# Attention scores in 32-row tiles, with the maxima turned on VectorE

### What is the reference?

```python
def attn(x, qkv_w, qkv_b, proj_w, proj_b):          # x: (16, 512, 128), H = 16, D = 8
    q, k, v = jnp.moveaxis((x @ qkv_w + qkv_b).reshape(b, n, 3, H, D), 2, 0)
    a = jax.nn.softmax(jnp.einsum('bnhd,bmhd->bhnm', q, k) * D ** -0.5, axis=-1)
    return jnp.einsum('bhnm,bmhd->bnhd', a, v).reshape(b, n, c) @ proj_w + proj_b

def ffn(x):                                          # each lin is x @ w.T * s
    h = silu(lin(x, w1)) * lin(x, w2)
    h = gelu(lin(h, h1)); h = gelu(lin(h, h2))
    return lin(h, w3)

x = x + layernorm(attn(layernorm(x)))
x = x + layernorm(ffn(layernorm(x)))
```

### Which lines change?

Each head now has a row tile of its own, 32 rows high: 24 rows of split products and two rows for the maximum (high and low part). `qk_rows` holds queries and keys of a group in the same 32 rows; the zeros are gone, and the ones come from one fill of the whole tile. Two transposed scores (heads 0 and 1, later 2 and 3) are issued back to back, and behind them two plain scores of the other two heads, then two fills. VectorE turns the maxima of a group with one transpose of 32-wide blocks, and they go by one DMA to a buffer in HBM and by two more into `qk_rows`. The lead of the plain scores is eight quarters instead of six; q and k get buffers of their own (`q_full`, `k_full`) and are made in slots 12 and 14 instead of 12 and 24; the four maxima fills are gone, with their copies on ScalarE.

```diff
-QROWS = 3 * 4 * D
-MROWS = 8
+HROWS = 32
+QROWS = 3 * D
+MROWS = 2
-LEAD = 6
+LEAD = 8
+SCORED = (2, 3, 0, 1)
...
-        k_rows = sb("k_rows", [P, H, N], F32R)
-        q_rows = sb("q_rows", [P, G, N], F32R)
+        qk_rows = sb("qk_rows", [P, G, 2, N], F32R)
...
             def move_kq(j, g):
...
-                sp.dma_start(q_rows[0:QROWS, g, :].bitcast(F32), q_split[32 * g:32 * g + 32].bitcast(F32)).then_inc(kq_moved[g], 16)
                 for i in range(4):
                     h = 4 * g + i
-                    sp.dma_start(k_rows[24 * i:24 * i + 24, h, :].bitcast(F32), k_split[D * h:D * h + D].bitcast(F32)).then_inc(kq_moved[g], 16)
+                    sp.dma_start(qk_rows[HROWS * i:HROWS * i + QROWS, g, :, :].bitcast(F32),
+                                 qk_split[D * h:D * h + D].bitcast(F32)).then_inc(kq_moved[g], 16)
+
+            def write_max(j, g):
...
+                sp.dma_start(max_lines[g % 2].rearrange("h (k c n) -> c (h k) n", k=NT, n=HROWS), max_turned[:, g % 2, :]).then_inc(max_written, 16)
+
+            def move_max(j, g):
...
+                wait_apart(sp, (max_written, 16 * (4 * j + g + 1)))
+                lines = max_lines[g % 2].rearrange("(i m) n -> i m n", m=MROWS)
+                for m in range(MROWS):
+                    sp.dma_start(qk_rows[QROWS + m::HROWS, g, 0, :].bitcast(F32), lines[:, m, :]).then_inc(max_moved[g], 16)
...
             def transposed_scores(b, t, i):
...
                 wait(pe, exp_done, n + 1 - {53: 2, 54: 4, 55: 2, 56: 4}.get(u, 3))
-                nc.tensor.matmul(sT_ps[:, sT_bank(u), :], k_rows[0:QROWS + MROWS, h, P * kt:P * kt + P],
-                                 q_rows[0:QROWS + MROWS, g, :], start=True, stop=True).then_inc(sT_done, 1)
+                rows = slice(HROWS * i, HROWS * i + QROWS + MROWS)
+                nc.tensor.matmul(sT_ps[:, sT_bank(u), :], qk_rows[rows, g, 1, P * kt:P * kt + P],
+                                 qk_rows[rows, g, 0, :], start=True, stop=True).then_inc(sT_done, 1)
...
-                wait(pe, max_done, 64 * j + 16 * g + 4 * qt + i - 1)
-                nc.tensor.matmul(s_ps[:, i % 2, :], q_rows[0:QROWS, g, P * qt:P * qt + P],
-                                 k_rows[0:QROWS, 4 * g + i, :], start=True, stop=True).then_inc(s_done, 1)
+                wait(pe, max_done, 64 * j + 16 * g + 4 * qt + place - 1)
+                i = SCORED[place]
+                rows = slice(HROWS * i, HROWS * i + QROWS)
+                nc.tensor.matmul(s_ps[:, place % 2, :], qk_rows[rows, g, 0, P * qt:P * qt + P],
+                                 qk_rows[rows, g, 1, :], start=True, stop=True).then_inc(s_done, 1)
...
             def body(b):
                 for t in range(QUARTERS):
-                    for i in range(4):
-                        if valid(b):
-                            transposed_scores(b, t, i)
-                        scores(b, t, i)
-                        fill(b, 4 * t + i)
+                    for pair in (0, 2):
+                        for i in (pair, pair + 1):
+                            if valid(b):
+                                transposed_scores(b, t, i)
+                        for place in (pair, pair + 1):
+                            scores(b, t, place)
+                        for i in (pair, pair + 1):
+                            fill(b, 4 * t + i)
                     outputs(b - 1 if t == 0 else b, (t - 1) % QUARTERS)
...
+                    wait_apart(dve, (max_split_done, 4 * j + g + 1), (max_moved[(g + 2) % G], 32 * (j + g // 2)))
+                    nc.vector.transpose(max_turned[:, g % 2, :], max_split[:, g % 2].rearrange("p i m k -> p (i m k)")).then_inc(max_turned_done, 1)
```

More of the change, by code:

```diff
@@ L152, in build @@
         xT = sb("xT", [P, 2, N], F32R)
-        q_split = sb("q_split", [P, 3, N], F32R)
-        k_split = sb("k_split", [P, 3, N], F32R)
+        q_full = sb("q_full", [P, N])
+        k_full = sb("k_full", [P, N])
+        qk_split = sb("qk_split", [P, 3, 2, N], F32R)
         v_tok = sb("v_tok", [P, NT, C])
-        maxes = sb("maxes", [P, 2, NT, 4])
-        max_split = sb("max_split", [P, 2, NT, MROWS])
+        maxes = sb("maxes", [P, 2, 4, NT])
+        max_split = sb("max_split", [P, 2, 4, MROWS, NT])
+        max_turned = sb("max_turned", [P, 2, HROWS])
+        max_lines = nc.dram_tensor("max_lines", (2, 4 * MROWS, N), F32, kind="Internal").ap()
         o_group = sb("o_group", [P, N])
@@ L205, in build @@
         max_split_done = sem("max_split_done")
+        max_turned_done = sem("max_turned_done")
+        max_written = sem("max_written")
+        max_moved = [sem(f"max_moved{g}") for g in range(G)]
         o_emptied = sem("o_emptied")
@@ L263, in wait_apart @@
                 ready.append((q, v))
-            eng.wait_ge(consts_pool, 5)
+            eng.wait_ge(consts_pool, 4)
             for q, v in ready:
@@ L298, in _ @@
             sp.dma_start(acts[:], h2_w.rearrange("(o p) i -> p o i", p=P)).then_inc(rows_loaded, 16)
-            sp.wait_ge(consts_pool, 5)
             sp.wait_ge(zeros_dve, 1)
             sp.wait_ge(zeros_pool, 1)
-            for i in range(4):
-                for row in (QROWS + i, QROWS + 4 + i):
-                    sp.dma_start(k_rows[row:row + 1].rearrange("p (g i) n -> p g i n", i=4)[:, :, i, :].bitcast(F32),
-                                 ones_row).then_inc(ones_placed, 16)
             def move_kq(j, g):
@@ L329, in body @@
                 move_kq(b, 3)
+                write_max(b, 1)
                 move_o(b - 1, 3)
+                move_max(b, 1)
                 if valid(b + 2) and (not isinstance(b, int) or b + 2 >= 1):
@@ L333, in body @@
                     sp.dma_start(x_in[:], xr[b + 2]).then_inc(x_in_loaded, 16)
+                write_max(b, 2)
+                if valid(b - 3):
+                    wait_apart(sp, (out_added, b - 2))
+                    sp.dma_start(outr[b - 3], y_out[:]).then_inc(out_stored, 16)
+                move_max(b, 2)
+                move_kq(b + 1, 0)
                 if valid(b):
@@ L336, in body @@
                     sp.dma_start(x_res[:], xr[b]).then_inc(x_res_loaded, 16)
[L337 to L340, removed]
+                move_kq(b + 1, 1)
+                write_max(b, 3)
                 move_o(b, 0)
-                for g in (1, 2):
-                    move_kq(b + 1, g)
-                    move_o(b, g)
+                move_max(b, 3)
+                move_o(b, 1)
+                move_kq(b + 1, 2)
+                write_max(b + 1, 0)
+                move_o(b, 2)
+                move_max(b + 1, 0)
             iterations(sp, body)
@@ L351, in _ @@
         def _(pe):
-            pe.wait_ge(consts_pool, 5)
+            pe.wait_ge(consts_pool, 4)
             pe.wait_ge(w_lo, 1)
@@ L358, in turn_weights @@
                     pe.wait_ge(rows_loaded, 16 * 5)
-                    for task in ("max3", "k"):
-                        wait(pe, emptied["act"], fill_count(0, task, "act"))
+                    wait(pe, emptied["act"], fill_count(0, "k", "act"))
+                    wait(pe, emptied["dve"], fill_count(0, "v", "dve"))
                 if n >= 2:
@@ L410, in fill @@
                     turn(b, "xT", lambda k: x_in[:, k, :])
-                if u in (12, 24) and valid(b + 1):
+                if u in (12, 14) and valid(b + 1):
                     wait(pe, xT_split, b + 2)
-                    a = u // 24
+                    a = u // 14
                     split_product(begin(b, "qk"[a]), [(lambda u: qkvp[:, u, C * a:C * a + C], lambda v: xT[:, v, :])]).then_inc(fill_done, 1)
[L415 to L423, removed]
                 if u == 16 and valid(b - 1):
@@ L467, in transposed_scores, with scores @@
             def transposed_scores(b, t, i):
-                g, kt, h, n = t // 4, t % 4, t // 4 * 4 + i, 64 * b + 4 * t + i
+                g, kt, n = t // 4, t % 4, 64 * b + 4 * t + i
                 if isinstance(b, int) and b == 0 and n == 0:
-                    pe.wait_ge(ones_placed, 16 * 8)
                     pe.wait_ge(zeros_dve, 2)
                 if kt == 0 and i == 0:
-                    at = (b - 1, "max0") if g == 0 else (b, f"max{g}")
-                    wait(pe, emptied["act"], fill_count(*at, "act"))
+                    wait(pe, max_moved[g], 32 * (b + 1))
                 u = 4 * t + i
                 wait(pe, exp_done, n + 1 - {53: 2, 54: 4, 55: 2, 56: 4}.get(u, 3))
-                nc.tensor.matmul(sT_ps[:, sT_bank(u), :], k_rows[0:QROWS + MROWS, h, P * kt:P * kt + P],
-                                 q_rows[0:QROWS + MROWS, g, :], start=True, stop=True).then_inc(sT_done, 1)
-            def scores(b, t, i):
+                rows = slice(HROWS * i, HROWS * i + QROWS + MROWS)
+                nc.tensor.matmul(sT_ps[:, sT_bank(u), :], qk_rows[rows, g, 1, P * kt:P * kt + P],
+                                 qk_rows[rows, g, 0, :], start=True, stop=True).then_inc(sT_done, 1)
+            def scores(b, t, place):
```

(51 more changed lines are left out.)

29 lines of the change are left out of this document (15 added, 14 removed).

### What did one profiled run look like?

The page is one execution under the profiler, slowest core; times in us unless marked ns, Lnnn a source line. Parts: engine busy times, 40 slices in busy tenths (PEclk is TensorE's granted clock), DMA queues, the critical chain, the costliest instruction groups (busy, mean ns, idle before and its releaser), DMA issues. The chain is left out here.

```text
span 1621.5 us, 24905 instructions
## 1 busy us (share of the span) xinstructions
PE 1471.1 (91%) x7100; PEld 910.5 (56%) x7100; DVE 1212.0 (75%) x2491; ACT 1021.5 (63%) x1642; POOL 479.0 (30%) x618
## 2 busy tenths in 40 slices
PE   3988999999999999999999999999999999998865
PEld 2444655665656566565656655565665656564543
DVE  4888778787878778687877868787787878777332
ACT  0545667676676767666666756667676666767432
POOL 3102223233333323333332323333232333312223
PEclk9999999999999999999999999999999999999977
DMA  5011102111110211111021111102111110100000
GB/s 132 17 37 31 35 20 43 23 40 24 35 29 19 49 23 39 25 38 21 19 49 23 39 23 35 26 19 49 23 39 26 41 25 24 34 15 20 14 1 13
DMA packets 52322, 50.06 MB, mean 31 GB/s; under 512 B 8720, under 2 KB 34704, under 8 KB 52272
## 3 DMA queue, kind: packets, MB, share of 16 engines
q1 hardware_dynamic: 52272, 49.45, 14.1%
HBM read 11.61 MB, written 4.19 MB: 10 GB/s over the span
## 5 line engine op out<-in xcount | busy, mean ns | idle before, releaser
L764 DVE TENSOR_REDUCE maxes<-s_ps 128x1 f32<-128x512 f32 x1024 | 693.4, 683 | 288.8 <-PE s_ps L489 285.1
L604 ACT ACTIVATE probs<-sT_ps 128x512 f32<-128x512 f32 x1024 | 592.7, 599 | 369.6 <-PE sT_ps L479 354.3
L479 PE MATMUL sT_ps<-q_rows,k_rows 104*128 104x512 f32 x1024 | 442.4, 432 | 13.5 <-ACT probs L604 13.5
L489 PE MATMUL s_ps<-k_rows,q_rows 96*128 96x512 f32 x1024 | 423.0, 415 | 21.5 <-DVE maxes L764 15.0
L479 PEld LDWEIGHTS sT_ps<-q_rows,k_rows 104*128 104x128 f32 x1024 | 195.5, 191 | 274.5 <-issue 164.0
L381 PE MATMUL fill_ps<-hid_a,h1T 128*128 128x512 f32 x768 | 240.5, 412 | 44.4 <-DVE hid_a L650 38.3
L501 PE MATMUL o_ps<-probs,v_cols 128*16 128x512 f32 x2048 | 277.1, 614 | 0.3
L381 PE MATMUL fill_ps<-hid_a,h2T 128*128 128x512 f32 x768 | 248.6, 406 | 6.3 <-ACT pre L524 4.7
L489 PEld LDWEIGHTS s_ps<-k_rows,q_rows 96*128 96x128 f32 x1024 | 199.1, 195 | 85.6 <-DVE maxes L764 50.5
L381 PEld LDWEIGHTS fill_ps<-hid_a,h1T 128*128 128x128 f32 x768 | 148.4, 197 | 85.8 <-DVE hid_a L650 44.6
L381 PEld LDWEIGHTS fill_ps<-hid_a,h2T 128*128 128x128 f32 x768 | 141.9, 190 | 39.1 <-ACT pre L524 7.3
(11 more groups left out here) (96 smaller groups left out, 1514.2 us busy)
## 6 DMA issues: line engine op xcount, KB each, us to landing
q_rows<-q_split SPq DMA_DIRECT2D x64, 192.0 KB
k_rows<-k_split SPq DMA_DIRECT2D x256, 48.0 KB
o_chan<-o_group SPq DMA_DIRECT2D x256, 32.0 KB
x_in<-in_L_attn_x SPq DMA_DIRECT2D x16, 256.0 KB, 2.7
x_res<-in_L_attn_x SPq DMA_DIRECT2D x16, 256.0 KB, 2.7
out_x<-y_out SPq DMA_DIRECT2D x16, 256.0 KB, 2.7
gated<-in_L_ffn_h_w SPq DMA_DIRECT2D x1, 1024.0 KB, 8.4
acts<-in_L_ffn_h_w SPq DMA_DIRECT2D x1, 1024.0 KB, 10.5
```

Source lines behind the costliest of these rows:

```text
L479: nc.tensor.matmul(sT_ps[:, sT_bank(u), :], k_rows[0:QROWS + MROWS, h, P * kt:P * kt + P], q_rows[0:QROWS + MROWS, g, :], start=True, stop ...
L489: nc.tensor.matmul(s_ps[:, i % 2, :], q_rows[0:QROWS, g, P * qt:P * qt + P], k_rows[0:QROWS, 4 * g + i, :], start=True, stop=True).then_in ...
L604: nc.scalar.activation(probs[:, t % 2, i, :], sT_ps[:, sT_bank(u), :], ACT.Exp, scale=SCALE).then_inc(exp_done, 1)
L764: nc.vector.reduce_max(maxes[:, g % 2, qt, i:i + 1], s_ps[:, i % 2, :], AX.X).then_inc(max_done, 1)
```

### What were the times without the change?

| of the profiled execution | value |
|---|---|
| its own span | 1621.5 us |
| TensorE matmul busy | 1471.1 us (91%) |
| VectorE busy | 1212.0 us (75%) |
| ScalarE busy | 1021.5 us (63%) |
| GpSimd busy | 479.0 us (30%) |
| instructions | 24905, of them 7100 matmuls |
| moved by DMA | 50.06 MB, mean 31 GB/s |

### Faster or slower?

Slower: a run takes 2.0% more time than it did.

The changed kernel took 1663.39 us (median of 4 runs, 1660.41 to 1664.7) beside 1628.88 us for the kernel before (4 runs on the same chip): a ratio of 1.0202, 95% interval 1.0172 to 1.0232. It is slower by 34.5 us. The profiled execution has a span of 1662.6 us, that of the kernel before 1621.5 us.

The account below looks back on a forecast made before the run. TensorE was taken to set the pace, VectorE close behind. Iterations falling from 94.5 to some 84 us save about 155 us: 1626 less 155 is 1471, plus 10 for pairs coming apart; predicted 1480 us, range 1395 to 1590 us.

Parts of the forecast that it names:

- 155 us off the full iterations: 15 steady iterations, each falling from 94.5 us to some 84 us, 10.5 us less apiece, together about 155 us.
- the turned maxima: Maxima leave TensorE and ScalarE for a small VectorE transpose and two DMAs, which have more than two quarters to land.
- the ends of the program stay: Time outside the 15 steady iterations, at the program's start and end, was taken as unchanged.
- the row groups overlap: Score matmuls on TensorE: the four row groups run at the same time, as column tiles of the value product do.
- way to end slower: Row groups don't overlap, pairs add standing time at two score banks: about 1650 us; chance of slower by over 0.5% 0.10.
- the saving in the array: Four score matmuls on TensorE take perhaps 0.35 us instead of 0.94 us, some 18 us less per iteration.
- the first stretch can fall only to about 55 us: First 59.4 us of an iteration, VectorE busy 50.85 us: falls only to about 55 us, as banks hand over singly.
- pairs that come apart: Allowance of 10 us added to the whole kernel's time, from 1471 us, for score pairs that come apart.
- the source of the gain: VectorE's wait for scores, 285 us in all, is where the iteration's fall to some 84 us comes from.
- the last third of the iteration: Second stretch, 35.1 us, limited by TensorE beside ScalarE with 19.96 us: taken from 35 us to 29 us.
- the clock as a risk: TensorE clock, granted at 0.90 in the second stretch against 1.00 in the first, may fall with an emptier TensorE; unpriced.

### Why was the prediction wrong?

The prediction was 1480 us in a range of 1395 to 1590 us; the change made the kernel slower, 1663.4 us against 1628.9 us (ratio 1.0202).

**The main cause.** The prediction took 155 us off the full iterations, and these gained nothing: 94.9 us each on the average, against 93.8 us before. TensorE runs its matmuls in the program's order (at 829 us two fills that needed nothing stood behind a waiting score), there are two banks for plain scores, and VectorE needs 0.68 us to take the maxima of one. The change issues two plain scores back to back. Whenever VectorE is behind, the second stands until a bank is free, and with it the fills and everything else that TensorE could have done. This stand is 11.4 us of a 95.6 us iteration (distance between the two plain scores), about as much as the row tiles and the turned maxima save (10 to 12 us), and TensorE's wait for maxima on the page of the profile went from 15.0 to 76.3 us over the kernel. The order of the pairs alone, put into the kernel before without any row tile, made it slower by 36 us (ratio 1.0214), 3 us in each full iteration. With maxima over half the keys, so that a bank is empty after 0.42 us, the changed kernel is the faster one: 1515.3 us against 1543.8 us for the kernel before with the same half maxima. Half maxima also take some 17 us of VectorE's work out of an iteration, so how much of the lost gain is the order and how much VectorE's load wasn't told apart. A smaller part is the clock: 6 us more of an iteration are at the lower level, worth 2 to 3 us by an estimate from iterations of one kernel that differ in it.

**Where the 34 us are.** That the gain is missing and that the kernel is slower are two things. Between the profiled spans, 41 us apart, 28 us lie ahead of iteration 2, 14 us in the 13 iterations 2 to 14, and the rest is 2 us shorter. The prediction said that "the ends of the program stay"; the start did not, and its loss isn't the pairs' (5 us there with the pairs alone).

**Right: the row groups overlap.** Four scores start within 0.01 us. The prediction's way to end slower, 1650 us, had them not overlap, since they share 128 columns. That didn't come true; its other half, pairs that add standing time at the two banks, did. The measured 1663 us are near it by luck, since 28 us of the loss lie in the start.

**Too high: the saving in the array, four scores in 0.35 us instead of 0.94 us, 18 us an iteration.** The prediction left out what it costs to go from the full array to row tiles and back: 327 ns ahead of a block of four, 427 ns behind its last score and 334 ns to the second fill, where 233 ns is the usual distance each time. Four scores cost 0.63 us, so the 32 blocks save about 10 us an iteration (32 x 0.30 us, and 1.5 us more since 16 of them follow a value product, behind which the switch was paid before as well). The Trainium skill states in "TensorEngine Tiling (Array Packing)", section "Key Properties", that a change of tiling mode drains TensorE; the distances of 327 and 427 ns agree with it. With the old order, and so 64 changes of mode for two scores each, the kernel took 1808.4 us.

**The step that failed: "the first stretch can fall only to about 55 us".** The first stretch is the first two thirds of an iteration, 59.4 us long before the change. The step took VectorE's busy time in it, 50.85 us, as the floor, put about 4 us of idle time on top, and added 10 us for the whole kernel for pairs that come apart. The stretch grew to 63.7 us with VectorE no busier (51.49 us). The prediction did say that TensorE would stand between the two scores of a pair, but the stand was 11.4 us in each iteration, 9.8 us of them in quarters 0 to 10, and the path from it to VectorE was missing. It didn't follow what stands behind the second score: the fills wait too, and what VectorE and ScalarE do next needs those fills and scores, so VectorE idles in turn: it waited 267.8 us for scores, nearly the 285.1 us of before, which the prediction had named as the source of the gain.

**Right in direction, too large: the last third of the iteration, 35 us to 29 us.** It fell to 31.9 us, half of the forecast. In quarters 12 to 15, with little for VectorE beside the maxima, four quarters went from 21.6 to 18.6 us.

**Open: the start.** The first two iterations and what precedes them lost 28 us (238.3 us against 209.9 us). The prediction named the clock as a risk and gave it no price; here it differs most. Reading the lower level from the trace's record of the granted clock, and from the durations ahead of that record's first change:

| first two iterations | us | of these at the lower level |
|---|---|---|
| before | 159.2 | 12 |
| before, order by pairs alone | 164.4 | 21 |
| changed | 182.3 | 131 |
| changed, unused matmuls in these two | 172.7 | 12 |
| changed, unused matmuls in later iterations | 181.1 | 123 |

The pairs aren't the reason, since alone they cost 5 us there. With the unused matmuls in the first two iterations, 37 us of added work, these took 9.6 us less at nearly the full clock. That was the one profiled execution; the kernel's median stayed at 1663.6 us. With half maxima the start was still 24 us longer with the change than without it (216.5 against 192.5 us). All this points to the clock, but how the 28 us are shared was not isolated.

**The turned maxima were no bottleneck.** Their transpose takes 0.21 us on VectorE. TensorE's only listed wait for a DMA is one of 8.3 us for queries and keys at the start (5.0 us before), so the two DMAs came in time. What left TensorE with the old transposes was 1.6 us an iteration. The longer lead of the plain scores and the new slots for q and k weren't taken out by themselves.

### What carries over to other kernels?

Work that overlaps inside an in-order engine must also be released together: a pair that is issued together but whose buffers come free one after the other turns the saved time into standing, and everything behind it stands too. Before counting an overlap, count the free buffers at the time of issue (here two banks, emptied at 0.68 us each) and put work without that wait between. A change of array mode has to be paid around each block, so small blocks can cost more than they save: with two scores to a block this kernel was 10% slower than before the change; a block of four saved 0.30 us of 0.93 us when nothing waited, and needed the pairs that made TensorE stand. A change that empties TensorE can also lower its clock: compare iterations at an equal granted clock before putting a price on the rest.

### What did the runs show of the hardware?

A change from full array to row tiles and back cost 94 ns ahead and 194 ns behind a block beyond the usual 233 ns, and 100 ns at the second matmul after it (starts in iterations 8 to 12 of the changed kernel). The Trainium skill gives in "TensorE: Matmul & The Clock Gate", section "Part 3: Packing small matmuls — row/col tiling", a speedup of 3.07 for four row tiles of 512 columns; here four take 0.44 us from the first start to the next fill against 0.93 us (2.1 times), and 1.5 times with the switches (0.63 us), so in this kernel the gain is less than the page's.

The column of the granted clock reads 1.00 for the first 56 us of either kernel, but the distances of matmuls say otherwise. Timeline of TensorE in the kernel before:

```profile
56.09 0.63 PE L489 MATMUL s_ps<-k_rows,q_rows 96*128 96x512 f32 x1
56.52 0.63 PE L479 MATMUL sT_ps<-q_rows,k_rows 104*128 104x512 f32 x1
...
60.56 0.39 PE L479 MATMUL sT_ps<-q_rows,k_rows 104*128 104x512 f32 x1
60.80 0.40 PE L489 MATMUL s_ps<-k_rows,q_rows 96*128 96x512 f32 x1
```

0.43 us from start to start, then 0.24 us: the lower level (1.2 GHz) and the upper (2.4 GHz). In the changed kernel the value product shows the lower one until much later:

```profile
116.87 1.91 PE L516 MATMUL o_ps<-probs,v_cols 128*16 128x512 f32 x8
118.71 0.70 PE L492 MATMUL sT_ps<-qk_rows 26*128 26x512 f32 x2
```

At the upper level the same eight matmuls take 1.05 us. The first change that the traces record comes at 58.7 us in the kernel before and at 119.2 us in the changed one. A stretch ahead of the first recorded change is to be read from durations.
